# A fused graph, expert and graph kernel: first sweep with all rows made first through a ring of eight, and gate products from tile 20

**Profile.** How to read it: one execution, slowest core, us unless ns; L and a number is a source line. 1 busy time by engine, 2 the same in 40 slices (tenths; PEclk the granted TensorE clock), 3 DMA queues, 4 the chain that set the end, 5 groups by cost and what they waited for, 6 DMA issues and landing times. The chain is left out here.

```text
span 1166.6 us, 23614 instructions
## 1 busy us (share of the span) xinstructions
PE 985.5 (84%) x6868; PEld 641.1 (55%) x6869; DVE 576.4 (49%) x1661; ACT 388.6 (33%) x792; POOL 345.6 (30%) x359
## 2 busy tenths in 40 slices
PE   5559999999823899999999999995299997997941
PEld 1235544444401699899899899894044443443421
DVE  5633412136699466566566566562561106144077
ACT  3482867676694233233233233231121000000000
POOL 3310000024474254454455454453241001001011
PEclk9879999999955899999999999998599998998976
DMA  9466799899784133232333332232898775776201
GB/s 355 166 214 223 273 325 322 305 329 370 256 274 137 34 51 45 50 51 45 50 50 46 50 52 44 50 52 36 278 419 315 237 265 202 260 244 215 92 29 44
DMA packets 87008, 199.97 MB, mean 171 GB/s; under 512 B 12784, under 2 KB 47088, under 8 KB 86832
## 3 DMA queue, kind: packets, MB, share of 16 engines
q1 hardware_dynamic: 65136, 164.70, 40.5%
q0 software_dynamic: 17648, 30.49, 13.4%
q10 hardware_dynamic: 4176, 4.19, 1.0%
HBM read 176.41 MB, written 22.94 MB: 171 GB/s over the span
## 5 line engine op out<-in xcount | busy, mean ns | idle before, releaser
L955 PE MATMUL bank<-adj_f,feat 128*128 128x512 f16 x1024 | 243.5, 393 | 22.4 <-DMA adj_f<-in_adjT 22.4
L1586 PE MATMUL bank<-adj_g,feat 128*128 128x512 f16 x1024 | 241.0, 393 | 11.3 <-DMA adj_g<-in_adjT 11.3
L1231 ACT ACTIVATE act_f<-bank,b_sb 128x256 f32<-128x256 f32 x304 | 127.4, 470 | 291.9 <-PE bank L1176 291.9
L1176 PE MATMUL bank<-rT,experts 128*128 128x256 f16 x1824 | 208.5, 275 | 3.5 <-DVE rT L1244 3.5
L1197 PE MATMUL bank<-experts,act_h 128*128 x1824 | 205.3, 273 | 1.4 <-DVE y_f L1276 1.4
L1176 PEld LDWEIGHTS bank<-rT,experts 128*128 x1824 | 179.9, 99 | 26.1 <-issue 4.0
L1197 PEld LDWEIGHTS bank<-experts,act_h 128*128 128x128 f16 x1824 | 176.9, 98 | 21.5 <-issue 1.7
L955 PEld LDWEIGHTS bank<-adj_f,feat 128*128 128x128 f16 x1024 | 97.4, 97 | 149.6 <-issue 19.2
L1094 POOL DMA_INDIRECT x_rows<-y,token x76 | 122.1, 1607 | 194.1 <-DVE y L1283 166.4
L1586 PEld LDWEIGHTS bank<-adj_g,feat 128*128 x1024 | 99.1, 97 | 142.9 <-issue 19.4
L837 ACT ACTIVATE spent<-adj_f 128x1024 f16<-128x1024 f32 x128 | 135.1, 1055 | 39.4 <-DMA adj_f<-in_adjT 33.7
(11 more groups left out here) (257 smaller groups left out, 873.5 us busy)
## 6 DMA issues: line engine op xcount, KB each, us to landing
adj_f<-in_adjT SPq DMA_DIRECT2D x128, 512.0 KB, 5.9
adj_g<-in_adjT SPq DMA_DIRECT2D x128, 512.0 KB, 5.0
unit_f<-in_W SPq DMA_DIRECT2D x16, 512.0 KB, 7.1
stage<-in_W SPq DMA_DIRECT2D x12, 512.0 KB, 7.4
x_ring<-in_x POOLq DMA_DIRECT2D x16, 256.0 KB, 7.4
x_rows<-agg SPq DMA_DIRECT2D x4, 1024.0 KB, 10.6
x_sb<-x_rows SPq DMA_DIRECT2D x4, 1024.0 KB, 9.3
agg<-in_x ACTq DMA_DIRECT2D x3, 1024.0 KB, 13.7
```

The costliest lines, as they stand in the source:

```text
L955: last = pe.matmul(mine(s)[ib * DC + c][:, :], feat0[:, j, h, c * P:(c + 1) * P], adj_0[j % RING][:, ib * HALF_SWEEP:(ib + 1) * HALF_SWEEP ...
L1176: last = pe.matmul(pb[2 + q][:, k * SLOT:(k + 1) * SLOT], w1_part(e * DC + (f // FQ * W2_UNIT0 + c), wh)[:, (f % FQ) * P:(f % FQ + 1) * P] ...
L1231: last = a.activation(act_f[q][:, k, :], pb[2 + q][:, k * SLOT:(k + 1) * SLOT], ACT.Gelu, bias=b1_sb[:, ds(e * FC + (2 * q + k), 1)], scal ...
L1586: last = pe.matmul(mine(s)[ib * DC + c][:, :], feat[:, ds(jg * RING2 + b, 1), h, c * P:(c + 1) * P].rearrange("p a d -> p (a d)"), adj_1[b ...
```

**Old kernel.**

| what | before |
| --- | --- |
| time, median of 3 runs | 1169.84 us (1168.48 to 1170.37) |
| the profiled execution | 1168.45 us |
| its span | 1166.6 us |
| mean granted TensorE clock | 0.923 |
| TensorE busy | 985.5 us (84%) |
| VectorE, ScalarE, GpSimd busy | 576.4, 388.6, 345.6 us |
| moved by DMA | 199.97 MB |

**Task.**

```python
# x: 4096 x 256, adj: 4096 x 4096 of zeros and ones, E = 8 experts, top 2, F = 1024
def gnn0(h, adj, W, b):                      # h = layernorm(x)
    A = (adj != 0).astype(h.dtype)
    return A @ (h @ W + b) / jnp.sum(A, axis=0)[:, None]

def ffn0(h, Wg, bg, W1, b1, W2, b2):         # h = layernorm(x)
    scores = softmax(h @ Wg + bg); top, idx = top_k(scores, 2); top /= top.sum(-1)
    hid = gelu(h @ W1[e] + b1[e])            # for each chosen expert e
    return sum(top * (hid @ W2[e] + b2[e]))

def gnn1(h, A, W, b):                        # h = layernorm(x)
    A_t = A + I; d = rsqrt(A_t.sum(1))
    return relu(((A_t * d[:, None] * d[None, :]) @ h) @ W.T + b)

x = x + gnn0(layernorm(x)); x = x + ffn0(layernorm(x)); x = x + gnn1(layernorm(x))
x = x + shift_by_nibbles(layernorm(x))       # elementwise, 32 columns of 256
```

**Patch.** All 32 blocks of rows are normalised before the weights are centred, through a ring `xn_ring` of eight buffers; ScalarE casts four blocks ahead and then 4/3 of a block beside each degree sum. The bias row is loaded after the last row is split, `split_w0` moves behind the tenth transposed block, the weights' work on TensorE goes from tiles 16 and 28 to 21 and 30, and the transposes and gate products begin at tile 20, three blocks beside a tile. In the fourth sweep a reload of x follows each store of rows. At the experts' start the transposes of the second slot are put inside the first slot's first layer, and VectorE takes them after the first quarter of `split_hidden`.

```diff
+XN_RING = 8
+    xn_ring = Region(SUM_AT, w.at)("xn_ring", [P, XN_RING, D], F32)
-    XT_FROM, ROWS_OUT_AT, ROWS_OUT_LAST = 14, 4, 20
+    XT_FROM, XT_EACH, ROWS_OUT_AT, ROWS_OUT_LAST = 20, 3, 4, 20
...
 # GpSimd
-            for n in range(2 * G):
-                split_row(n, n % 2)
+            for n in range(NT):
+                split_row(n)
             pool.wait_ge(sem("weights_loaded"), 16 * len(weights))
...
+            pool.wait_ge(sem("w0_centred"), 1)
+            pool.dma_start(w_f[LAST % P:LAST % P + 1, 0, DC - 1, :], b0.rearrange("(a n) -> a n", a=1)).then_inc(sem("b0_loaded"), 16)
...
-            for n in range(2 * G, NT):
-                split_row(n, n % 2)
...
-            for n in range(G):
+            for n in range(2 * G):
                 low_row(n)
                 if n % 2:
                     store_pair(n - 1)
-            for m in range(G, G + G // 2):
-                load_x_again(m)
...
+                    load_x_again(G + n // 2)
...
 # VectorE
-                    v.wait_ge(sem("hid_lo_ready"), n + 1)
-                    v.tensor_scalar(xn[:, n % 2, :], agg[:, n, :], mv0[:, n, 0:1], r[:, n:n + 1], ALU.subtract, ALU.mult
+                    if n >= XN_RING:
+                        v.wait_ge(sem("hid_lo_ready"), n + 1 + 2 - XN_RING)
+                    v.tensor_scalar(xn_ring[:, n % XN_RING, :], agg[:, n, :], mv0[:, n, 0:1], r[:, n:n + 1], ALU.subtract, ALU.mult
                                     ).then_inc(sem("xn_ready"), 1)
...
-            for g in range(3):
+            for g in range(len(PIECES)):
                 row_factors(g)
                 rows(g)
             centre_weights()
-            row_factors(3)
-            rows(3)
-            row_factors(4)
             split_unit(0)
-            rows(4)
-            split_w0()
             split_unit(1)
             for n in range(NT):
                 take_transposed(n)
                 if n == 10:
                     take_w0T()
+                    split_w0()
...
 # ScalarE
+            def next_high_rows(n, until):
+                for n in range(n, until):
+                    starts = [at for at, tiles in PIECES]
+                    if n in starts:
+                        row_roots(starts.index(n))
+                    high_row(n)
+
+            next_high_rows(0, 4)
             for j in range(NT):
+                next_high_rows(min(NT, 4 + j * 4 // 3), min(NT, 4 + (j + 1) * 4 // 3))
                 add_degree(0, j)
-                if j < 12:
-                    if j in (0, 4, 8):
-                        row_roots(2 + j // 4)
-                    high_row(G + 2 * j)
-                    high_row(G + 2 * j + 1)
-                if j == 13:
+                if j == 23:
                     a.wait_ge(sem("b0_loaded"), 16)
...
 # TensorE
-                if j == 16:
+                if j == 21:
                     pe.wait_ge(sem("b0_loaded"), 16)
...
-                if j == 28:
+                if j == 30:
                     pe.wait_ge(sem("w0T_ready"), 1)
...
-                if XT_FROM <= j < XT_FROM + NT // 2:
...
-                    for n in (2 * (j - XT_FROM), 2 * (j - XT_FROM) + 1):
+                if j >= XT_FROM:
+                    for n in range((j - XT_FROM) * XT_EACH, min(NT, (j - XT_FROM + 1) * XT_EACH)):
                         transpose_row(n)
                         if n:
                             gate_row(n - 1)
-                if j == XT_FROM + NT // 2:
-                    gate_row(NT - 1)
+            gate_row(NT - 1)
...
 # experts, TensorE
                 for q in range(FQ):
+                    if q == 2 and meanwhile is not None:
+                        meanwhile()
                     pe.wait_ge(sem("act_f_ready"), s * FQ + q + 1)
...
-            first_layer(0, 0)
-            next_transposes(1, 1, 1)
+            first_layer(0, 0, lambda: next_transposes(1, 1, 1))
...
 # experts, VectorE
-            split_hidden(0, 0)
+            split_hidden(0, 0, range(0, 1))
             next_rows(1, 1)
+            split_hidden(0, 0, range(1, FQ))
```

More of the change, by code:

```diff
@@ L416, in _, with split_row @@
             pool.iota(slots_i[:, :], [[SLOT, 2 * MAX_PAIRS]], base=0, channel_multiplier=0).then_inc(sem("numbers_set"), 1)
-            def split_row(n, i):
+            def split_row(n):
                 pool.wait_ge(sem("hid_hi_ready"), n + 1)
-                pool.tensor_tensor(feat0[:, n, 1, 0:LAST], xn[:, i, 0:LAST], feat0[:, n, 0, 0:LAST], ALU.subtract
+                pool.tensor_tensor(feat0[:, n, 1, 0:LAST], xn_ring[:, n % XN_RING, 0:LAST], feat0[:, n, 0, 0:LAST], ALU.subtract
                                    ).then_inc(sem("hid_lo_ready"), 1)
             pool.sem_inc(sem("hid_lo_ready"), 2)
-            for n in range(2 * G):
-                split_row(n, n % 2)
+            for n in range(NT):
+                split_row(n)
             pool.wait_ge(sem("weights_loaded"), 16 * len(weights))
@@ L431, in _ @@
             pool.dma_start(x_rows[T:, :], zrow[:, 0:D]).then_inc(sem("spare_zeroed"), 16)
-            pool.wait_ge(sem("w0_centred"), 1)
-            pool.dma_start(w_f[LAST % P:LAST % P + 1, 0, DC - 1, :], b0.rearrange("(a n) -> a n", a=1)).then_inc(sem("b0_loaded"), 16)
-            for n in range(2 * G, NT):
-                split_row(n, n % 2)
             pool.wait_ge(sem("spare_zeroed"), 32)
@@ L831, in high_row @@
                 a.wait_ge(sem("xn_ready"), n + 1)
-                a.copy(feat0[:, n, 0, 0:LAST], xn[:, n % 2, 0:LAST]).then_inc(sem("hid_hi_ready"), 1)
+                a.copy(feat0[:, n, 0, 0:LAST], xn_ring[:, n % XN_RING, 0:LAST]).then_inc(sem("hid_hi_ready"), 1)
             def add_degree(s, j):
@@ L1010, in _ @@
                 weight_work(j)
-                if XT_FROM <= j < XT_FROM + NT // 2:
-                    if j == XT_FROM:
-                        pe.wait_ge(sem("ident16_ready"), 1)
-                        pe.wait_ge(sem("wgx_ready"), 3)
-                    for n in (2 * (j - XT_FROM), 2 * (j - XT_FROM) + 1):
+                if j == XT_FROM:
+                    pe.wait_ge(sem("ident16_ready"), 1)
+                    pe.wait_ge(sem("wgx_ready"), 3)
+                if j >= XT_FROM:
+                    for n in range((j - XT_FROM) * XT_EACH, min(NT, (j - XT_FROM + 1) * XT_EACH)):
                         transpose_row(n)
@@ L1164, in expert_of, with first_layer @@
                 return pe.value_load(table[0:1, ds(s, 1)], min_val=0, max_val=E - 1)
-            def first_layer(s, i):
+            def first_layer(s, i, meanwhile=None):
                 e = expert_of(s)
@@ L1245, in take_rows, with split_hidden @@
                               ).then_inc(sem("rT_ready"), 1)
-            def split_hidden(s, i):
+            def split_hidden(s, i, parts=range(FQ)):
                 v.wait_ge(sem("y_ps_ready"), s + 1)
-                for q in range(FQ):
+                for q in parts:
                     v.wait_ge(sem("act_f_ready"), s * FQ + q + 1 + FQ)
```

**Forecast.** The prediction took TensorE to be starved in the first sweep, waiting for adjacency tiles and transposed rows. 1169.8 less 20 (first sweep) less 3 (experts' start) gave about 1147 us, range 1139 to 1156 us, chance 0.94 for faster.

**Outcome.** The edit saved 2.2% of the run time.

| what | before | after |
| --- | --- | --- |
| time, median | 1170.11 us (4 runs, 1168.48 to 1171.45) | 1144.58 us (4 runs, 1143.1 to 1145.06) |
| ratio | | 0.9783, 95% interval 0.9768 to 0.9799 |
| span of the profiled execution | 1166.6 us | 1141.3 us |
| mean granted TensorE clock | 0.923 | 0.931 |
| start of the first f16 copy of the first sweep's sums | 118.40 us | 96.72 us |

What follows compares the result with a forecast made beforehand.

Steps and rivals of the forecast that it cites:

- The mechanism of the first sweep: First sweep: TensorE, starved of adjacency tiles and transposed rows, gets them sooner; work ends about 20 us earlier.
- 23.2 us of idle time: First sweep, one 29.5 us stretch with TensorE busy 6.35 us: the 23.2 us of idle time go.
- 3 us of slow clock: First sweep, same stretch at granted clock 0.70: about 3 us of slow clock go with the idle time.
- new waits: First sweep: late bias row, third unit's load ahead of tile 22, second sweep waiting for gates; 6 us for all three.
- the late tiles: First sweep: ScalarE, standing behind the rows, refills ring slots late; TensorE waits 22.4 us for adjacency tiles.
- the late transposed rows: First sweep: bank-freeing copy stands behind the weights' split on VectorE; TensorE waits 17.8 us, one wait 14.9 us.
- The three rows beside a tile: First sweep, transposes and gate products: three rows beside a tile should cost about 1.7 us.
- The reloads of x I count as nothing: Reloads of x in the fourth sweep: counted as no gain.
- The wait of 2.62 us goes, with the transposes' latency some 3 us: Experts' start: the wait before the second slot's first layer goes, with the transposes' latency some 3 us gained.
- The rival: First sweep from tile 20: new waits drop the clock to 1.2 GHz, 38 us more, 1185 us; chance of slower 0.03.

**Why the prediction was right, and two terms too small.**

The kernel took 1144.58 us where 1170.11 us were measured before, 25.5 us less. The prediction said 1147 us, 23 us less (20 from the first sweep, 3 from the experts' start, nothing from the reloads of x). The mechanism of the first sweep came as forecast; two smaller terms were sized too small.

**The main cause: two waits of TensorE in the first sweep.** Before, TensorE waited 8.3 us for a tile of the adjacency and 14.9 us for a transposed row:

```profile
48.94 5.15 PE L955 MATMUL bank<-adj_f,feat 128*128 128x512 f16 x16 [8.30 <-DMA adj_f<-in_adjT]
...
69.39 0.27 PE L979 MATMUL bank<-wgx,xT 128*128 128x16 f16 x4 [14.86 <-DVE xT L583]
```

Between 40 and 69.5 us it was busy 6.35 us at a mean granted clock of 0.70. After, with all rows made ahead of the weights through eight buffers and the gate products begun at tile 20, it is busy all of 40 to 53 us at 1.00, and the sweep's sums are copied from 96.7 us on instead of 118.4. The later sweeps kept this: at the fourth sweep's end the gain is still 19.8 us. The prediction said 20, from 23.2 us of idle time and 3 us of slow clock less 6 us of new waits. That the sum is so close is partly luck: the new waits took 4.9 us and not 6, and about 2 us and not 3 are left for the clock and all else (an estimate: 19.8 less the 17.9 us by which TensorE's waits in the first sweep fell).

**The chain behind it.** For the late tiles the prediction blamed ScalarE, which stood behind the rows and so released the ring slots late. It is so, with one link that it did not spell out: VectorE made the fourth piece of rows only after the weights' centring, whose last instruction waited 4.33 us for TensorE's own product after tile 10 (37.05 us). ScalarE had idled 8.78 us when it started that piece's square root at 40.79 us, and its next degree sum, which freed the slot, began at 43.36 us; SyncE issued the load at 44.58 us, and the tile came at 48.94 us:

```profile
37.05 0.17 DVE L558 SCALAR_TENSOR_TENSOR wgc<-bank,wg_sb 128x16 f32<-128x16 f32 x1 [4.33 <-PE bank L989]
...
40.79 0.21 ACT L828 ACTIVATE norm<-norm 128x8 f32<-128x8 f32 x1 [8.78 <-DVE norm L510]
...
43.36 1.05 ACT L837 ACTIVATE spent<-adj_f 128x1024 f16<-128x1024 f32 x1
```

For the late transposed rows the prediction blamed the weights' split, which stood ahead of the copies on VectorE. That is one half. Of the 14.9 us some 8 passed while VectorE still made the last rows, until 62.3 us; then it waited 4.23 us for ScalarE, whose share of the split stood behind its casts of the same rows, and made its first copy at 68.92 us:

```profile
66.57 0.69 DVE L564 SCALAR_TENSOR_TENSOR w0s<-w_f,w0s 128x512 f16<-128x512 f32 x1 [4.23 <-ACT w0s L891]
```

What shows the chain of the tiles: in the two kernels that kept that order (one with only the ring of eight added, one with only the late gate products) TensorE's wait of 8.3 us for a tile stays to the tenth of a microsecond. In the change and in all four trial kernels with rows made first it is gone. Those kernels also spread ScalarE's casts over more tiles (4/3 rows a tile, not two); the two were never run apart, so how much each of them does is not shown.

**No part does it alone.** Of three parts (the ring of eight, the late gate products, the order of the rows), with only the ring of eight the kernel took 1165.95 us. With only the later gate products it took 1162.4 us, and with only the order of the rows 1165.91 us, because what was won at the tiles came back as a wait of 17.3 us for the gate weights at tile 14. These three give 3.6, 7.1 and 2.8 us, 13.5 together; the three at once, without the parts outside the sweep, took 1151.04 us beside 1168.69 us for the kernel before, 17.7 us. The ring is worth 5.0 to 5.6 us inside the change (1149.58 us without it), the late start 5.4 to 6.0 us (1150.02 us without it). Ring and late gates without the order were not run, so what the order is worth beside them is not measured.

**The new waits.** The prediction allowed 6 us for the late bias row, for the load of the third unit of expert weights, which stands in SyncE's queue ahead of tile 22, and for gates that end with the sweep. The wait for the bias row was 3.2 us: GpSimd issued its load at 55.68 us, behind the last row, and it took 5.8 us to land. The wait for the gates was 1.7 us. The load held the queue's next instruction from 42.8 to 52.9 us, as foreseen. No wait of TensorE for a tile shows there: ScalarE could sum tile 22 from 59.04 us on, and TensorE was waiting for the bias row until 61.52 us, so the load's own cost is hidden behind that:

```profile
59.04 1.06 ACT L827 ACTIVATE spent<-adj_f 128x1024 f16<-128x1024 f32 x1 [1.64 <-DMA adj_f<-in_adjT]
```

The three rows beside a tile cost 3.15 less 1.8, or some 1.4 us, where 1.7 were estimated.

**The terms that were mis-sized.** "The reloads of x I count as nothing": they gave 1.6 to 1.7 us. The time from the fourth sweep's end to the first list of tokens fell from 66.5 to 64.8 us, and rose to 66.4 us when the reloads were put back. In the 66.5 us after the fourth sweep VectorE was busy 60.0 us and TensorE 24.4, and before the change VectorE waited 1.45 us there for a reload:

```profile
312.82 0.88 DVE L659 SCALAR_TENSOR_TENSOR agg<-bank,rdeg,x_ring 128x256 f32<-128x256 f32 x2 [1.45 <-DMA x_ring<-in_x]
```

"The wait of 2.62 us goes, with the transposes' latency some 3 us": the experts' start gave 4.2 us. The term missed the clock. After the wait the second slot's layer ran at 0.75 and took 6.9 us; without it the same 48 matmuls take 5.2 us at 1.00 (two thirds of the 7.8 us of 72 matmuls). That is what the Trainium skill, page "TensorE: Matmul & The Clock Gate", Part 1: The HAM clock gate, section "What's actually happening", says of the clock: "the default state is throttled, and activity releases the throttle"; the trace agrees, with 0.75 behind the gap and 1.00 without it. The wait of 2.62 us and the 1.7 us of clock make 4.3. With the reloads and the experts' start put back as before, the kernel took 1151.04 us, 6.5 to 7.9 us more than the whole change; the two terms read from the profiles make 5.8 to 5.9 of it.

**The rival.** The prediction's way to a slower kernel, new waits that leave the last twelve tiles at 1.2 GHz, did not come. Between 53 and 66 us the clock was 0.87 around the 3.2 us wait, and from 66 to 96.7 us it was 1.00:

```profile
66.00:96.70 30.70, 27.96 (x295) 16.48 (x292) 13.30 (x32) 6.98 (x13) 0.00 (x0) 1.00 0.67 222
```

**What to carry to other kernels.**

When two long waits of one engine lie close together, look for the in-order engine that stands behind both (here ScalarE behind VectorE's rows), and expect that mending one alone moves part of the idle time to the other. Here three mends gave 3 to 7 us each alone, 13.5 added up, and together nearly 18. Price a wait at the start of a dense stretch with the clock behind it too, and look for the path in each stage: a transfer that TensorE never waits for can still end a stage that VectorE paces.

**What the runs showed of the hardware.**

A gap of 2.62 us in TensorE's work was followed by a layer at a granted clock of 0.75, although the layer before it had run at 0.77, with its last microsecond and the transposes behind it at 1.00. A second kernel with the same gap had 0.76 in that layer, and the changed one, without the gap, 1.00. After the wait of 17.3 us the next 8.3 us ran at 0.50, which is the level of 1.2 GHz, and around one of 3.2 us the 13 us from 53 to 66 us had 0.87. The same wait (3.3 us) with the same instructions around it had 0.80 in another kernel's execution, so what a wait costs in clock is not fixed by its length. The wait on a semaphore that VectorE raises three times was put down by the trace to "issue" in three kernels (17.3, 6.9 and 6.7 us); only VectorE's own timeline named what ended it.
